# A decoder layer on one core: step 0's router weights by a selector product, and a new order from head 13 to step 5

## The chip, the cores and the metric

The kernel runs on one core of a Trainium2 chip. The metric is the device time of one execution in microseconds (us); the median of three runs of the kernel before is 631.54 us (630.58 to 633.2).

The engines are named as in the profile: PE is TensorE's matmul, PEld its weight load, DVE is VectorE, ACT is ScalarE, POOL is GpSimd, SP is SyncE, which here only issues DMAs. Each engine works through its own instructions in the order in which they are written; engines meet at semaphores.

## The reference, cut to what matters

x is 4 x 256 x 256 (1024 tokens of width 256), everything in fp32.

```python
x = layernorm(x + attention(x, W_Q, W_K, W_V, W_O))        # 16 heads of 128, causal
x = layernorm(x + mamba(ctx, z=x, ...))                     # 256 channels, 16 states, a scan over 256 positions
x = layernorm(x + ffn(x, ...))                              # 16 experts of 176, top 4, and a shared one of 704

# mamba: u, dt, B, C come from ctx alone; x enters at the end only
def step(state, inp):
    d, b, c, u = inp
    dA = exp(d[..., None] * A)
    state = state * dA + (d * u)[..., None] * b[:, None, :]
    return state, einsum('bdn,bn->bd', state, c)
y = (y + D * u) * silu(z)

# ffn
probs = softmax(x @ router_w.T);  vals, idx = top_k(probs, 4)
for each expert:  acc += w[:, None] * ((silu(x @ gw.T) * (x @ uw.T)) @ dw.T)
out = acc + sigmoid(x @ se_gate_w.T) * shared(x)
```

## The kernel before

The layer is one hand-ordered program. No scheduler moves anything: the order of each engine is the order of its code, and buffers are single or double, guarded by semaphores.

**Precision.** Each large matmul is three products (lines 1407 to 1409): every operand is split into a rounded part `_hi` and a remainder `_lo`, and hi x hi, lo x hi and hi x lo are summed in PSUM. ScalarE mostly makes `_hi` (a rounding copy), VectorE or GpSimd the `_lo` (a subtraction). For weights, GpSimd's `split` (lines 454, 456) makes both parts, or `lo_part` (line 654) the remainder alone where ScalarE has rounded.

**Heads.** The 16 attention heads come first (22 units before them, then pairs of heads; the last heads, 10 to 15, are taken in two halves of the tokens so that half A, tokens 0 to 511, is done before half B). Beside attention, which TensorE carries, the other engines run the state-space scan: for each of 16 states and two halves (j = 0 to 31) ScalarE makes the decay `da` (line 795), GpSimd the input `dbu` (line 505), VectorE the scan (`state`, line 1137) and the product with C (`stage`, line 1145), and a DMA queued by GpSimd adds that product to `y` (line 513). Two buffers of each serve in turn, so scan j makes way for decay and input of j + 2.

**Norm and router of half A** lie in heads 13 to 15: statistics on VectorE (`stats`, lines 1263 to 1271), rstd as a power on GpSimd (`norm_scale`, line 659), which VectorE waits for before it makes `nbias`; silu and norm on ScalarE (line 936); gating of `y` on VectorE (1280); TensorE adds the turned `y` (1598), the second norm follows, TensorE turns x2 (1607), makes the router's logits and turns them (1621); VectorE picks the top four (`route_shares`, `route_top`, lines 1295 to 1326); TensorE turns the weights into 20 groups x 512 tokens (1628), and ScalarE copies them to `w_groups` and stores them, each repeated, in memory (`w_blocks`, lines 973, 975). From there SP loads them for each tile of hidden units, spread over 128 partitions (`load_weights`, line 361).

**Steps.** The feed-forward layer runs over 28 tiles of 128 hidden units: in steps 0 to 5 two tiles each on half A, in steps 6 to 11 on half B, and from step 12 on one tile on both. A step has, for each of its two parts c: gate and up (TensorE, 12 products of 512 columns), silu (ScalarE, line 982), `hidden` = silu x up (VectorE, 1341, up read from PSUM), `weigh` = hidden x router weight (VectorE, 1349), its rounding `h_hi` (ScalarE, 989), its remainder `h_lo` (GpSimd, 665: the names q_lo and k_lo, whose buffers it uses), and `down` (TensorE, 24 products of 256 columns for both parts) into the accumulators `acc`. Before down of step 0, `acc` is opened anew (1416) and set to the residual (1332). Gate and up of a step wait for `hidden` of the step before.

In steps 0 to 5 half B is brought as far: its last scans 30 and 31, its sum, gating, second norm, x2 and router.

## Time and profile before

| | |
|---|---|
| Median of three runs | 631.54 us (630.58 to 633.2) |
| Profiled execution: its time, its span | 630.58 us, 628.7 us |
| TensorE busy (matmul) | 573.0 us, 91% of the span |
| VectorE, ScalarE, GpSimd busy | 427.7, 377.7, 427.9 us |
| Mean granted clock of TensorE | 0.976 of full |
| Chain that ended last | TensorE 61%, VectorE 16%, ScalarE 12% |

The busy line of TensorE in 40 equal slices is full but for the slices between the heads and the first steps, some 300 to 425 us from the start. A row of the timeline gives start, duration, engine, line, operation, tiles, count, and in brackets how long the engine was idle before it and what released it. "Granted clock" is a share of TensorE's full clock of 2.4 GHz.

### The profile page before, as it was taken

How to read it: one execution, taken by the hardware profiler on the slowest of the kernel's cores; microseconds unless marked ns; L12 is line 12 of the kernel's file. 1: busy time of each engine (PE TensorE's matmuls, PEld its weight loads, DVE VectorE, ACT ScalarE, POOL GpSimd, SP SyncE). 2: the span in 40 equal slices, each digit the busy share in tenths (PEclk: the TensorE clock that was granted, in tenths of full speed). 3: DMA queues.
4: the chain of work that ended last, by engine and by line, in shares of the span. 5: the costliest groups of instructions: out<-in, count | busy, mean ns of one | idle time of the engine just before them, and what ended most of it. 6: DMA issues, size and time to landing. Idle time of an engine off the chain costs nothing.

```text
span 628.7 us, 10479 instructions
## 1 busy us (share of the span) xinstructions
PE 573.0 (91%) x3588; PEld 503.0 (80%) x3588; DVE 427.7 (68%) x827; ACT 377.7 (60%) x880; POOL 427.9 (68%) x363
## 2 busy tenths in 40 slices
PE   6899898999999989999798765999999999999994
PEld 4658877988989889888698655878888888888884
DVE  3858899999898898998878973853333444433334
ACT  4789889777787777867877743464543332222222
POOL 5807965776888779873544868666887666666652
PEclk9989999999999999999989986999999999999998
DMA  6041373846847476573661576346543444343322
GB/s 239 1 151 60 84 175 81 185 87 145 180 110 172 108 172 162 140 169 79 168 171 37 142 184 154 103 143 163 150 146 99 110 116 116 107 108 106 108 57 67
DMA packets 40681, 79.45 MB, mean 126 GB/s; under 512 B 4564, under 2 KB 13148, under 8 KB 40508
## 3 DMA queue, kind: packets, MB, share of 16 engines
q1 hardware_dynamic: 35136, 60.64, 34.0%
q0 software_dynamic: 4880, 17.30, 14.2%
q10 hardware_dynamic: 620, 0.94, 0.7%
q8 instruction: 24, 0.39, 0.3%
q14 instruction: 21, 0.17, 0.1%
HBM read 59.47 MB, written 2.10 MB: 98 GB/s over the span
## 4 chain that ended last, share of the span: by engine, by line
PE 61%; DVE 16%; ACT 12%; issue 4%; DMA 3%; POOL 2%; SPq 0%; POOLq 0%; ACTq 0%; DVEq 0%
PE ring L1407 15%; PE ring L1408 14%; PE ring L1409 14%; PE acc L1407 5%; PE acc L1409 5%; PE acc L1408 5%; DVE state L1137 4%; ACT prob L789 2%; DMA y<-stage 2%; ACT prob L780 2%; DVE z_lo L1081 2%; ACT prob L787 2%; ACT prob L778 2%; DVE stage L1145 1%; DMA stage<-in_xT 1%
## 5 line engine op out<-in xcount | busy, mean ns | idle before, releaser
L1341 DVE TENSOR_TENSOR over_v_hi<-over_pT_hi,ring 128x512 f32<-128x512 f32 x56 | 38.4, 686 | 121.1 <-PE ring L1409 116.0
L505 POOL TENSOR_TENSOR dbu<-dtu,bc 128x1024 f32<-128x1024 f32 x32 | 81.4, 2546 | 23.4 <-DVE state L1137 22.0
L982 ACT ACTIVATE over_pT_hi<-ring 128x512 f32<-128x512 f32 x56 | 33.5, 599 | 97.0 <-PE ring L1409 95.2
L1407 PE MATMUL ring<-xT_hi,wqk_hi 128*128 128x512 f32 x208 | 84.0, 404 | 2.4 <-issue 1.5
L1408 PE MATMUL ring<-xT_lo,wqk_hi 128*128 128x512 f32 x208 | 82.1, 395 | 0.0
L1409 PE MATMUL ring<-xT_hi,wqk_lo 128*128 128x512 f32 x208 | 81.8, 393 | 0.0
L1137 DVE TENSOR_TENSOR_SCAN state<-da,dbu 128x1024 f32<-128x1024 f32 x32 | 77.0, 2407 | 0.9 <-ACT da L795 0.9
L1349 DVE TENSOR_TENSOR over_v_hi<-over_v_hi,over_v_lo 128x512 f32<-128x512 f32 x56 | 54.6, 979 | 12.8 <-DMA over_v_lo<-w_blocks 6.1
L1407 PE MATMUL ring<-xT_hi,over_u 128*128 128x512 f32 x144 | 58.4, 405 | 5.3 <-DVE over_v_hi L1341 5.1
L665 POOL TENSOR_TENSOR q_lo<-over_v_hi,q_hi 128x512 fp32r<-128x512 f32 x28 | 37.4, 1355 | 36.7 <-ACT q_hi L989 36.7
L513 POOL DMA_DIRECT2D y<-stage x32 | 28.7, 896 | 44.5 <-DVE stage L1145 22.8
L665 POOL TENSOR_TENSOR k_lo<-over_v_hi,k_hi 128x512 fp32r<-128x512 f32 x28 | 36.7, 1318 | 31.1 <-ACT k_hi L989 29.7
L1408 PE MATMUL ring<-xT_lo,over_u 128*128 128x512 f32 x144 | 57.7, 401 | 0.0
L1409 PE MATMUL ring<-xT_hi,over_u 128*128 128x512 f32 x144 | 57.6, 400 | 0.0
L1145 DVE TENSOR_TENSOR stage<-state,bc 128x1024 f32<-128x1024 f32 x32 | 55.2, 1724 | 0.1
L1407 PE MATMUL ring<-k_hi,q_hi 128*128 128x128 f32 (+1 forms) x128 | 38.9, 304 | 12.9 <-DVE z_lo L1081 10.9
L1407 PEld LDWEIGHTS ring<-xT_hi,wqk_hi 128*128 128x128 f32 x208 | 39.6, 190 | 13.7 <-issue 3.0
L1409 PEld LDWEIGHTS ring<-xT_hi,wqk_lo 128*128 128x128 f32 x208 | 39.5, 190 | 8.7
L1408 PEld LDWEIGHTS ring<-xT_lo,wqk_hi 128*128 128x128 f32 x208 | 39.6, 190 | 6.9
L795 ACT ACTIVATE da<-dt,a_neg 128x510 f32<-128x510 f32 x64 | 42.5, 716 | 3.1 <-DVE state L1137 3.1
L778 ACT ACTIVATE prob<-prob,smin 128x128 f32<-128x128 f32 x64 | 25.0, 391 | 26.1 <-DVE smin L1125 26.1
L1407 PE MATMUL acc<-wo_hi,q_hi 128*128 128x256 f32 x112 | 32.9, 294 | 6.9 <-POOL q_lo L665 6.9
(216 smaller groups left out, 1983.0 us busy)
## 6 DMA issues: line engine op xcount, KB each, us to landing
bc<-bc_dram SPq DMA_DIRECT2D x64, 256.0 KB, 4.4
y<-stage POOLq DMA_DIRECT2D x32, 512.0 KB, 7.0
over_v_lo<-w_blocks SPq DMA_DIRECT2D x16, 512.0 KB
over_v_lo<-w_blocks SPq DMA_DIRECT2D x24, 256.0 KB
wqk_raw<-in_wqk SPq DMA_DIRECT2D x18, 256.0 KB, 4.1
wv_raw<-in_wf SPq DMA_DIRECT2D x14, 256.0 KB, 3.1
wqk_raw<-in_wf SPq DMA_DIRECT2D x14, 256.0 KB, 2.7
dt<-in_wf SPq DMA_DIRECT2D x12, 256.0 KB, 3.2
```

What stands on the lines that cost most here:

```text
L505: pool.tensor_tensor(dbu[:, s % 2, :].rearrange("p (m t) -> p m t", t=CH), dtu[:, :, half * CH:(half + 1) * CH], b_all[:, s, :].unsqueeze( ...
L665: pool.tensor_tensor(h_lo[i][:, s], hidw[:, s], h_hi[i][:, s].bitcast(F32), ALU.subtract)\
L778: act.activation(prob[:, b, 0:P], prob[:, b, 0:P], ACT.Exp, bias=smin[:, b, 0:1], scale=-1.0, accum_out=ssum[:, b, 0:1]).then_inc(exp_done, 1)
L795: part = act.activation(da[:, s, 2 * m:2 * m + 2, 1:], dt[:, m, half * CH:(half + 1) * CH].rearrange("p (b s) -> p b s", s=SEQ)[:, :, 1:], ...
L982: act.activation(silu_g[:, s], bank(2 + 2 * c), ACT.Silu).then_inc(silu_d, 1)
L1137: dve.tensor_tensor_scan(state[:, s, :], da[:, s].rearrange("p b s -> p (b s)"), dbu[:, s, :], 0.0, ALU.mult, ALU.add).then_inc(scanned, 1)
L1145: dve.tensor_tensor(cstate[:, s % 2, :].rearrange("p (m t) -> p m t", t=CH), state[:, s % 2, :].rearrange("p (m t) -> p m t", t=CH), c_all ...
L1341: dve.tensor_tensor(hid[:, s], silu_g[:, s], bank(3 + 2 * c), ALU.mult).then_inc(hid_d, 1)
L1349: dve.tensor_tensor(hidw[:, s], hid[:, s], w_unit[i][:, s], ALU.mult).then_inc(hidw_d, 1)
L1407: pe.matmul(dst, lhs[0], rhs[0], start=start and n == 0, stop=False, skip_group_check=True)
L1408: pe.matmul(dst, lhs[0], rhs[1], start=False, stop=False, skip_group_check=True)
L1409: mm = pe.matmul(dst, lhs[1], rhs[0], start=False, stop=n == last, skip_group_check=True)
```

## The change

- **Step 0's weights.** GpSimd builds a 0/1 matrix `pick` (20 groups x 256 hidden units) at the start. TensorE multiplies it, behind gate and up (0, 1), with `w_groups` into the two PSUM banks that the norm of half A has left; `weigh_first` reads the weights there. The load of step 0's weights from memory goes; step 2's takes its place at once.
- **Splits.** The second pair of gate/up tiles (2 and 3) is rounded by ScalarE, GpSimd makes the remainder only; down tile 1 is split before scan input 31, not after.
- **Scans.** Decay 31 goes to a buffer of its own in `prob` (`last_da`), whose first column VectorE zeroes in head 15; so ScalarE makes it without waiting for scan 29. hidden(0, 0) comes ahead of scan 29, hidden(0, 1), step 0's weightings and the setting of `acc` ahead of scan 30. The router's top four go ahead of scan 29 too.
- **z's lower parts, nbias.** In head 13 VectorE makes z's lower parts before it waits for rstd (`norm_shift` is a part of its own), in head 14 k's.
- **The last sum.** Product 31 is added to `y` by VectorE (`add_last`) in step 2, no DMA.
- **Half B.** The turned y, x2, logits, and turned weights of half B come one gate-and-up later on TensorE; statistics, norm and router are moved to match on the other engines. GpSimd makes step 0's remainder `h_lo` first of its work after the heads.

```diff
 def w_count(step):
+    skipped = 32 * (1 - step % 2)
...
-                if step >= 2:
+                if step > 2:
                     sp.wait_ge(hidw_d, NC * (step - 1))
...
-            for step in range(2):
+            for step in (1, 2):
                 load_weights(step)
...
-                load_weights(step - 2)
+                if step > 4:
+                    load_weights(step - 2)
...
+            lo_h(0, 0)
             norm_scale(2, 1)
+            pool.wait_ge(up_f, NC)
+            for n in loads_of(2):
+                split_gate_up(n, False)
+            split_down(2, True)
             sum_part(2 * STATES - 2)
-            for n in loads_of(1):
-                split_down(n, True)
+            split_down(3, True)
...
-            make_da(1, 1, STATES - 1, 2 * STATES - 1)
+            act.wait_ge(last_zero, 1)
+            for m in range(DM):
+                part = act.activation(last_da[:, m, :, 1:],
+                                      dt[:, m, CH:].rearrange("p (b s) -> p b s", s=SEQ)[:, :, 1:],
+                                      ACT.Exp, scale=a_neg[:, m, STATES - 1:STATES])
+            part.then_inc(da_done, 1)
+            for n in loads_of(1):
+                round_gate_up(n)
...
+            def weigh_first(c):
+                s = slice(c * CH, (c + 1) * CH)
+                dve.wait_ge(hid_d, c + 1)
+                dve.wait_ge(w_first, c + 1)
+                dve.tensor_tensor(hidw[:, s], hid[:, s], acc_bank(0, c), ALU.mult).then_inc(hidw_d, 1)
...
+            def add_last():
+                dve.wait_ge(cmul, 2 * STATES)
+                dve.wait_ge(y_summed, 16 * (2 * STATES - 1))
+                whole = y[:, 1, :, :].rearrange("p m t -> p (m t)")
+                dve.tensor_tensor(whole, whole, cstate[:, 1, :], ALU.add).then_inc(y_whole, 1)
...
-                        if step == 4 and c == 0:
-                            route_shares(1)
+                        if step == 3 and c == 0:
+                            stats(1, 1, turned)
...
             gate_up(0, 1)
+            pe.wait_ge(groups_d, 1)
+            pe.wait_ge(pick_set, 3)
+            for c in range(NC):
+                pe.matmul(acc_bank(0, c), pick[:, c * P:(c + 1) * P], w_groups[:, 0:CH], start=True, stop=True)\
+                  .then_inc(w_first, 1)
             gate_up(1, 0)
-            pe.wait_ge(groups_d, 1)
+            pe.wait_ge(hidw_d, NC)
             open_acc(0, DK)
             gate_up(1, 1)
             for step in range(2, FULL0):
                 down(step - 2)
+                if step == 4:
+                    turn_x2(1)
+                gate_up(step, 0)
                 if step == 3:
                     turn_y(1)
...
-                gate_up(step, 0)
-                if step == 4:
-                    turn_logits(1)
...
-                if step == 3:
-                    turn_x2(1)
+                if step == 4:
+                    turn_logits(1)
```

VectorE in head 13, before, from k's lower parts and the statistics to the first masked scores:

```order
L1266 BN_AGGR mv<-stat 128x2 x2
L1269 TENSOR_SCALAR veps<-mv 128x4
L1271 SCALAR_TENSOR_TENSOR nbias<-mv,rstd 128x4
L1137 SCALAR_TENSOR_TENSOR state<-da,dbu 128x1024
L1081 TENSOR_TENSOR z_lo<-ring,z_hi 128x512 x2
```

The same place now:

```order
L1298 BN_AGGR mv<-stat 128x2 x2
L1301 TENSOR_SCALAR veps<-mv 128x4
L1105 TENSOR_TENSOR z_lo<-ring,z_hi 128x512 x2
L1308 SCALAR_TENSOR_TENSOR nbias<-mv,rstd 128x4
L1161 SCALAR_TENSOR_TENSOR state<-da,dbu 128x1024
```

z's two lower parts stand before the instruction that waits for rstd (`nbias`), and so before the scan.

VectorE from the end of the heads to step 1, before; `over_v_hi<-over_pT_hi,ring` is hidden, `over_v_hi<-over_v_hi,over_v_lo` the weighting, `state` a scan, `stage` a product with C, `acc<-x_res` the setting of the accumulators:

```order
L1271 SCALAR_TENSOR_TENSOR nbias<-mv,rstd 128x4
L1341 TENSOR_TENSOR over_v_hi<-over_pT_hi,ring 128x512
L1137 SCALAR_TENSOR_TENSOR state<-da,dbu 128x1024
L1341 TENSOR_TENSOR over_v_hi<-over_pT_hi,ring 128x512
L1145 TENSOR_TENSOR stage<-state,bc 128x1024
L1137 SCALAR_TENSOR_TENSOR state<-da,dbu 128x1024
L1145 TENSOR_TENSOR stage<-state,bc 128x1024
L1332 COPY acc<-x_res 128x1024
L1349 TENSOR_TENSOR over_v_hi<-over_v_hi,over_v_lo 128x512 x2
```

The same stretch now, from the second hidden of step 0 (the first stands ahead of scan 29, further up) to the weightings of step 1:

```order
L1387 TENSOR_TENSOR over_v_hi<-over_pT_hi,ring 128x512
L1393 TENSOR_TENSOR over_v_hi<-over_v_hi,acc 128x512 x2
L1378 COPY acc<-x_res 128x1024
L1308 SCALAR_TENSOR_TENSOR nbias<-mv,rstd 128x4
L1161 SCALAR_TENSOR_TENSOR state<-da,dbu 128x1024
L1387 TENSOR_TENSOR over_v_hi<-over_pT_hi,ring 128x512
L1169 TENSOR_TENSOR stage<-state,bc 128x1024
L1419 SCALAR_TENSOR_TENSOR state<-prob,dbu 128x1024
L1387 TENSOR_TENSOR over_v_hi<-over_pT_hi,ring 128x512
L1169 TENSOR_TENSOR stage<-state,bc 128x1024
L1400 TENSOR_TENSOR over_v_hi<-over_v_hi,over_v_lo 128x512 x2
```

Step 0's hidden, weighting (from `acc`, not `over_v_lo`) and the setting of `acc` stand before the scans 30 and 31; step 1's hidden stand between them and its weightings behind them.

GpSimd from scan input 31 (`dbu`) on, before; `y<-stage` are the sums' DMAs, `wo` and `dtu` belong to down tiles, `wqk_lo` to gate and up tiles:

```order
L505 TENSOR_TENSOR dbu<-dtu,bc 128x1024
L513 DMA y<-stage 128x1024
L454 TENSOR_SCALAR wo_hi<-inw 128x256
L456 TENSOR_TENSOR wo_lo<-inw,wo_hi 128x256
L659 TENSOR_TENSOR rstd<-veps,mhalf 128x4
L513 DMA y<-stage 128x1024
L454 TENSOR_SCALAR wo_hi<-dtu 128x256
L456 TENSOR_TENSOR wo_lo<-dtu,wo_hi 128x256
L454 TENSOR_SCALAR wo_hi<-dtu 128x256
L456 TENSOR_TENSOR wo_lo<-dtu,wo_hi 128x256
L654 TENSOR_TENSOR wqk_lo<-wqk_raw,wqk_hi 128x512
L654 TENSOR_TENSOR wqk_lo<-wv_raw,wqk_hi 128x512
```

Behind the last of these stood one more sum's DMA and then step 0's `q_lo`. Now:

```order
L511 TENSOR_TENSOR dbu<-dtu,bc 128x1024
L519 DMA y<-stage 128x1024
L671 TENSOR_TENSOR q_lo<-over_v_hi,q_hi 128x512 x2
L665 TENSOR_TENSOR rstd<-veps,mhalf 128x4
L660 TENSOR_TENSOR wqk_lo<-wqk_raw,wqk_hi 128x512
L660 TENSOR_TENSOR wqk_lo<-wv_raw,wqk_hi 128x512
L460 TENSOR_SCALAR wo_hi<-dtu 128x256
L462 TENSOR_TENSOR wo_lo<-dtu,wo_hi 128x256
L519 DMA y<-stage 128x1024
L460 TENSOR_SCALAR wo_hi<-dtu 128x256
L462 TENSOR_TENSOR wo_lo<-dtu,wo_hi 128x256
L671 TENSOR_TENSOR k_lo<-over_v_hi,k_hi 128x512 x2
```

Step 0's remainder `q_lo` now stands right behind the sum's DMA, ahead of rstd, the down splits and the gate and up remainders.

## Rows read from the trace of the kernel before

**Rows 1.** Waits of TensorE from 285 to 440 us: total, times, longest.

```profile
PE acc L1407 <- POOL q_lo L665: 6.9, 1, 6.9
PE ring L1407 <- DVE over_v_hi L1341: 5.1, 1, 5.1
...
PE acc L1628 <- DVE wr L1326: 2.6, 2, 1.5
...
PE acc L1598 <- DVE y L1280: 1.3, 1, 1.3
```

**Rows 2.** Stretches: length, busy of PE, PEld, DVE, ACT, POOL; clock, DMA, GB/s.

```profile
369.80:373.40 3.60, 3.60 (x9) 2.82 (x10) 3.60 (x3) 3.60 (x9) 0.00 (x0) 0.53 0.64 171
384.60:390.40 5.80, 5.79 (x26) 5.70 (x27) 2.94 (x3) 1.55 (x3) 4.05 (x3) 0.50 0.79 192
425.00:618.00 193.00, 193.00 (x1112) 169.41 (x1111) 76.14 (x93) 64.96 (x115) 132.95 (x135) 1.00 0.41 113
```

**Rows 3.** Timeline of TensorE: weights turned, step 3's gates, x2, down(2), logits.

```profile
361.32 0.61 PE L1628 MATMUL acc<-ident,wr 128*20 128x128 f32 x4 [1.50 <-DVE wr L1326]
...
401.81 0.48 PE L1407 MATMUL ring<-xT_hi,over_u 128*128 128x512 f32 x1
...
407.51 1.03 PE L1607 MATMUL acc<-ident,x_res 128*128 128x128 f32 x8
408.30 0.36 PE L1407 MATMUL acc<-wo_hi,q_hi 128*128 128x256 f32 x1
...
411.25 0.39 PE L1407 MATMUL acc<-xT_hi,rw_hi 128*18 128x512 f32 x1
```

**Rows 4.** Timeline of VectorE in heads 13 and 14.

```profile
306.71 0.76 DVE L1263 BATCH_NORM_STATS2 stat<-acc 128x6 f32<-128x256 f32 x2
...
309.92 0.16 DVE L1271 SCALAR_TENSOR_TENSOR nbias<-mv,rstd 128x4 f32<-128x4 f32 x1 [1.24 <-POOL rstd L659]
...
316.00 0.29 DVE L1123 CUSTOM_DVE_ANT_0 prob<-ring,mask 128x128 f32<-128x128 f32 x1 [0.64 <-PE ring L1409]
...
336.35 0.38 DVE L1271 SCALAR_TENSOR_TENSOR nbias<-mv,rstd 128x4 f32<-128x4 f32 x1 [1.23 <-POOL rstd L659]
```

**Rows 5.** Timeline of ScalarE from the last decay to half B's norm.

```profile
358.16 1.33 ACT L795 ACTIVATE da<-dt,a_neg 128x510 f32<-128x510 f32 x2 [3.15 <-DVE state L1137]
...
360.81 0.60 ACT L982 ACTIVATE over_pT_hi<-ring 128x512 f32<-128x512 f32 x1
...
369.17 1.93 ACT L936 ACTIVATE x_res<-acc,nbias,rstd 128x256 f32<-128x256 f32 x4 [4.24 <-DVE nbias L1271]
```

**Rows 6.** Line forms: ns least/median/most, first to last start, shape, count.

```profile
L1341 DVE TENSOR_TENSOR over_v_hi<-over_pT_hi,ring x56: 660/687/690, 369.1 to 614.7; 128x512 f32<-128x512 f32 x56
...
L1349 DVE TENSOR_TENSOR over_v_hi<-over_v_hi,over_v_lo x56: 675/876/1844, 378.2 to 615.4; 128x512 f32<-128x512 f32 x56
...
L665 POOL TENSOR_TENSOR q_lo<-over_v_hi,q_hi x28: 1270/1295/1740, 382.9 to 608.6; 128x512 fp32r<-128x512 f32 x28
```

**Rows 7.** The page's costliest groups: scan and product with C; two rows of C.

```profile
L1137 DVE TENSOR_TENSOR_SCAN state<-da,dbu 128x1024 f32<-128x1024 f32 x32 | 77.0, 2407 | 0.9 <-ACT da L795 0.9
...
L1145 DVE TENSOR_TENSOR stage<-state,bc 128x1024 f32<-128x1024 f32 x32 | 55.2, 1724 | 0.1
...
343.44 2.26 DVE L1145 TENSOR_TENSOR stage<-state,bc 128x1024 f32<-128x1024 f32 x1
...
372.44 1.22 DVE L1145 TENSOR_TENSOR stage<-state,bc 128x1024 f32<-128x1024 f32 x1
```

**Rows 8.** The chain of waits: four fp32 products of 512 columns, eight records.

```profile
30.69 3.56 PE ring L1506 x8
```

**Rows 9.** Step 8's weight load and weighting; the page's median of a broadcast load.

```profile
448.52 0.59 SPq L361 DMA_DIRECT2D over_v_lo<-w_blocks  x1
...
455.77 0.69 DVE L1349 TENSOR_TENSOR over_v_hi<-over_v_hi,over_v_lo 128x512 f32<-128x512 f32 x1 [2.97 <-DMA over_v_lo<-w_blocks]
...
bc<-bc_dram SPq DMA_DIRECT2D x64, 256.0 KB, 4.4
```

More of the change, by code:

```diff
@@ L1195, in pair_dve @@
                             route_shares(0)
+                            dve.memset(last_da[:, :, :, 0:1], 0.0).then_inc(last_zero, 1)
                         times_c(0, j, loads)
@@ L1346, in weigh @@
                 dve.wait_ge(ld_w[i], loads)
-                if not first:
-                    dve.wait_ge(hlo_d, NC * (step - 1) + c + 1)
+                dve.wait_ge(hlo_d, NC * (step - 1) + c + 1)
                 dve.tensor_tensor(hidw[:, s], hid[:, s], w_unit[i][:, s], ALU.mult).then_inc(hidw_d, 1)
```

106 lines of the change are left out of this document (69 added, 37 removed).

## The prediction

> **What bounds the kernel now.** I read the waits of TensorE first, then the stretches by clock, then the rows of the single engines around each wait. From 425 us to 618 us TensorE is busy for 193.0 of 193.0 us at full clock [rows 2]: whatever reaches 425 us earlier ends earlier by the same amount, as the last 10 us behind it are not touched. So only the waits before that count. Between 285 and 440 us they are few and long [rows 1]: 5.1 us for the first product of step 0 (hidden(0,0) on VectorE), 6.9 us for the lower half of its weighted product on GpSimd, 2.6 us in two waits for the router's weights (1.50 of them in step 0 [rows 3], so 1.1 in step 5) and 1.3 us for the gating. Behind the two long ones TensorE runs 3.6 us at a granted clock of 0.53 and 5.8 us at 0.50 [rows 2], which is near its lower level, 1.2 GHz: at that share of the full clock they lose 1.7 and 2.9 us. What can be had in steps 0 to 5 is 5.1 + 6.9 + 2.6 + 1.3 + 1.7 + 2.9 = 20.5 us.
>
> **Heads 13 and 14.** In head 13 VectorE stands 1.24 us for rstd, which GpSimd makes, and only behind it come the scan and the lower parts of z, for which TensorE's scores wait [rows 4]. Now the two z parts fill that 1.24 us, and as the scores then run earlier, the last mask no longer waits its 0.64 us. In head 14 k's lower parts fill 1.23 us of the same kind [rows 4]. VectorE, on which this stretch's exponentials and the next head hang, is ahead by 1.24 + 0.64 + 1.23 = 3.1 us. The bounds are 0 (ScalarE's own sequence holds) and 6 us (TensorE's pauses there go, with their slow clock); I take 3.1, as the rows on VectorE's own waits are the nearest.
>
> **Step 0, in the times of the trace before.** The out-projection ends at 361.32 - 1.50 = 359.8 us [rows 3]. ScalarE's last decay waited 3.15 us for a scan and started at 358.16; its new buffer waits for a memset alone, so it starts at 355.0. From its start to the end of the first silu took 3.25 us (360.81 + 0.60 - 358.16) [rows 5]; the two weight roundings that ScalarE takes over add about 1.1 (a plain activation of 512 columns is 0.60). Silu is ready at 359.4 and hidden(0,0), now ahead of the scan, at 360.1. From there VectorE runs a scan (2.41), a product with C (1.72) [rows 7], statistics (309.92 - 1.24 - 306.71 = 2.0 [rows 4]), hidden(0,1) and the two weightings, 0.69 each [rows 6]: 368.2. The weightings read PSUM for the router's weights, as hidden does, so hidden's row prices them; the bounds are 0.66 and 1.84, least and most of the two lines.
>
> TensorE runs beside it: the turn of the weights 0.5, then gate and up of 12 products, 2.85 each ((407.51 - 401.81) / 2 [rows 3]), with the two selector products between. These are full fp32; four fp32 products of 512 columns took 3.56 us [rows 8], so two cost 1.8, bounds 0.5 (as single passes) and 2.5 (first ones of a slow clock). It opens the accumulators at 368.2 where gate and up of step 1's first part would let it at 367.8, and is through the second part at 371.5 (0.4 for the opening). The load of step 0's weights through memory, its store and wait, is no longer in the path. The three instructions that build the selector stand among GpSimd's set-up, ahead of a wait for weights, and cost nothing; without that cover they would be some tenths of a microsecond on a 20-partition tile.
>
> Here the order of GpSimd counts. Before, the lower half of step 0's product stood behind two down splits, two gate lower parts and the last sum's DMA, and TensorE stood 6.9 us for it [rows 1]. Now it is first: rounding 0.6 on ScalarE and 1.30 on GpSimd [rows 6] make it 370.2, ahead of TensorE. The 20.5 us of waits and slow clock lose most of their causes.
>
> **What is late next.** VectorE now waits for rstd of half B behind that same lower part: 370.2 + 1.24, so 371.5. Behind it in its queue stand scan 30, hidden(1,0), C, the last scan, hidden(1,1), C and the weighting of step 1: 2.41 + 0.69 + 1.72 + 2.41 + 0.69 + 1.72 + 0.88 (twice) [rows 6, 7], that is 374.6 for hidden(1,0), 379.4 for hidden(1,1) and 382.9 for the end. TensorE runs down(0), 2.95 (411.25 - 408.30 [rows 3]), to 374.5; gate and up of step 2 to 377.5; then it stands 1.9 us for hidden(1,1). Down(1) stands 1.6 us for rounding and lower half of the weighting at 382.0 and ends at 386.9. GpSimd then has its second lower half (385.2), two down parts of half that width, some 0.7 each, and two gate parts of the width of a lower half, 1.30 [rows 6]: 387.9 and 389.2; gate and up (3,0) stand 1.0 us. Gating lies beside it, and the added whole sum (one pass of 1024 columns, as C: 1.72, bounds 1.22 and 2.26 [rows 7]) too; its cover is the wait for GpSimd, and without it it would cost all of its length. TensorE turns y, runs gate and up (3,1) and down(2) to 398.4.
>
> There one larger wait forms. The loads of step 3's weights stand in SP's queue behind the two raw loads that wait for GpSimd's gate part at 389.2. Such a load was issued at 448.52 and its weighting released at 455.77 [rows 9]: 7.25 us. So the weighting (3,0) starts at 396.7, and statistics of half B are queued right behind it: 0.88 + 2.0 + 1.24 + 0.2 and four norms of ScalarE, 1.93 [rows 5], make x2 ready at 403.0. TensorE is there at 398.4 and stands 4.6 us; a stop of 5.1 us was followed by 1.7 us of loss to the slow clock, the row nearest to it. Bounds for this stop: 0 (it lands in the 4.4 us that a broadcast of the same size from memory took [rows 9], with quicker C products) and 7.
>
> **The sum.** Before, x2 was turned at 407.51 with down(2) still to run, 2.95; now at 403.0 with down(2) done. 4.5 + 2.95 + the 1.1 of step 5's router wait (covered, since its turn now stands behind a gate and up) - 1.7 = 6.9, and 3.1 of heads 13 and 14: 10.0 us. That makes 620.6 against the profiled execution's 630.58. The median of the runs, 631.54, stands 1.0 above, so 621.6. C products at their shortest (1.22 instead of 1.72 [rows 7], two of them in the chain) and a load nearer to 4.4 than 7.25 take 3 to 4 us more. I take a little under half of that: **620.0 us**; this case's own range is 616.5 to 623.5.
>
> **A rule that speaks against it.** Hidden, whose second input is in PSUM, took 660 to 690 ns in all of its 56 rows; the weighting, of the same shape with both inputs in SBUF, took 675 to 1844 [rows 6]. The Trainium skill (SBUF — State Buffer, "Who interferes with whom") says that a VectorE instruction with two SBUF inputs and a GpSimd instruction that reads SBUF share a port under an exclusive lock, so that the later one waits. The trace agrees with that for the old weights. By that rule the weighting from PSUM escapes the lock, and the denser VectorE and GpSimd queues of steps 1 to 3 meet it more often; the second rival prices this from rows.
>
> **The rivals.**
> 1. The stop at x2 doesn't form: the weights land early, or TensorE itself is later there. For it speaks the 4.4 us of the other broadcast; against it that this load, like the one of 7.25 us, follows raw loads in the same queue. It gives back 4.6 + 1.7: 621.6 - 6.3 = 615.3, down to 612 with the shorter rows.
> 2. The two queues block each other: the two weightings at 1.84 instead of 0.88 and the lower halves at 1.74 instead of 1.30, and C at 2.26 [rows 7] instead of 1.72 (twice): 1.9 + 0.9 + 1.1 = 3.9; where half of the 3.1 of heads 13 and 14 is lost as well, to ScalarE's own sequence, 5.5. It ends at 625.5 to 627.
> 3. Slower: the loads of the weights come to set the pace of steps 2 to 11. Each two steps make a ring: weighting, rounding, two lower halves, down parts, gate parts, load: 0.9 + 0.6 + 2.6 + 1.5 + 2.6 + 7.25 = 15.5 us, against 17.3 us that TensorE needs for two steps (4 of 2.85 and 2 of 2.95). It decides from a landing of over 9 us, where the transfers are crowded. At 12 us each step is 1.5 us longer, over ten steps 15 us: 636. Against it: the row of 7.25 is from such a crowded step, and TensorE stands nowhere from 425 us on.
> 4. The change moves waits without removing them, since the selector products are themselves held by the copy of the router's weights on ScalarE: 628 to 632.
>
> **How the numbers follow.** The forecast 0.50, rival 1 0.24, rival 2 0.14, rival 4 0.06, rival 3 0.06. The range of 8 in 10 goes from rival 1's lower rows to just past rival 2: 612.5 to 627.5. About 0.5%, 3.2 us, is what a measurement can tell from no change: faster means under 628.4. The forecast, rival 1 and most of rival 2 are there: 0.87; the rest of rival 2 and most of rival 4 within: 0.07; rival 3 and a part of rival 4 slower: 0.06.
>
> **What would show it.** Right, if TensorE's waits for hidden and for the lower half of step 0 are gone, if the accumulators open within 1 us of the gate and up before them, if VectorE has no wait over 0.3 us for rstd in heads 13 and 14, if the largest wait left between 345 and 425 us is the one for x2 (3 to 6 us) with the weighting (3,0) released by a load, and if TensorE stays full afterwards. Wrong, if the slow clock covers more than 6 us after 345 us, if a scan's partner on GpSimd is late, or if steps 6 to 12 show waits of TensorE.

## The result, and the profile after

The changed kernel takes 625.36 us (median of five runs, 624.81 to 628.72); the kernel before, run beside it on the same chip, 633.2 us. The ratio is 0.990, with a 95% interval of 0.987 to 0.993: about 6.4 us faster by this ratio of all runs (the two medians lie 7.8 us apart), where 620.0 us, some 11.5 us less than the median then known, was forecast. The time lies in the range of 612.5 to 627.5 us; the gain by the ratio is a little over half of the forecast one. Two later measurements of the same kernel gave 0.990 (0.985 to 0.994) and 0.991 (0.988 to 0.995).

The waits of TensorE from 285 to 440 us, in the profiled execution of 624.81 us (span 623.0 us): total, times, longest.

```profile
PE acc L1666 <- ACT x_res L951: 2.9, 1, 2.9
PE ring L1466 <- DVE over_v_hi L1387: 2.6, 1, 2.6
PE acc L1657 <- DVE y L1326: 1.7, 3, 0.8
PE ring L1466 <- DVE v_lo L1105: 1.7, 1, 1.7
PE ring L1466 <- POOL over_u L660: 1.7, 1, 1.7
...
PE acc L1466 <- POOL k_lo L671: 1.2, 1, 1.2
...
PE acc L1687 <- DVE wr L1372: 0.5, 1, 0.5
```

The two long waits of [rows 1], 6.9 us for the first lower half and 5.1 us for hidden(0,0), are gone. What stands instead was mostly forecast by place: x2 (2.9, forecast 4.6), hidden of step 1 (2.6, for hidden(1,0); 1.9 were forecast for hidden(1,1)), the lower half of step 1 (k_lo, 1.2, forecast 1.6), a lower part of step 3's gates (over_u, 1.7, forecast 1.0). The 1.7 us for the turned y and the wait for v_lo (1.7, at 323.9 us) had no term in the sum, and of step 5's router wait, which was counted as covered, 0.5 us are left. The same in stretches (length; busy time of PE, PEld, DVE, ACT and POOL; granted clock, DMA share, GB/s):

```profile
345.00:385.00 40.00, 33.95 (x185) 26.62 (x184) 35.08 (x58) 24.50 (x52) 32.65 (x28) 0.96 0.69 157
376.00:379.00 3.00, 2.37 (x6) 1.90 (x7) 3.00 (x3) 1.93 (x4) 1.26 (x3) 0.54 0.49 135
385.00:425.00 40.00, 33.42 (x198) 27.87 (x199) 26.42 (x55) 20.57 (x41) 28.57 (x24) 1.00 0.39 111
425.00:612.00 187.00, 187.00 (x1078) 164.16 (x1078) 69.05 (x90) 62.02 (x111) 131.58 (x133) 1.00 0.41 114
```

From 425 us on TensorE is as full as in [rows 2]; it is further in its work there. The clock falls to 0.54, near the lower level, behind the 2.6 us stop for hidden, and stays at 1.00 from 385 to 425 us, though TensorE stood 2.9 us for x2 there. That is so in this profile alone. In the two later profiles of the same kernel, and in one of it with GpSimd's first split held back (under "The start"), the stop for x2, 2.6 to 2.9 us, is followed by a slow stretch (the second profile, then the one with the hold):

```profile
404.00:410.00 6.00, 4.74 (x18) 3.93 (x19) 2.97 (x3) 5.25 (x12) 4.14 (x4) 0.72 0.56 164
```

```profile
401.00:406.00 5.00, 4.94 (x19) 4.18 (x20) 1.86 (x3) 4.03 (x10) 2.81 (x2) 0.66 0.62 170
```

At these shares of the full clock 1.7 us are lost in each.

VectorE in the same trace, hidden(0,0), the weightings of step 0, half B's shift, scan 30, the added whole sum, the gating and the weighting (3,0), from the timeline:

```profile
358.82 0.69 DVE L1387 TENSOR_TENSOR over_v_hi<-over_pT_hi,ring 128x512 f32<-128x512 f32 x1 [0.55 <-ACT over_pT_hi L997]
...
366.35 1.27 DVE L1393 TENSOR_TENSOR over_v_hi<-over_v_hi,acc 128x512 f32<-128x512 f32 x2
...
371.36 1.26 DVE L1308 SCALAR_TENSOR_TENSOR nbias<-mv,rstd 128x4 f32<-128x4 f32 x1 [1.80 <-POOL rstd L665]
372.54 3.46 DVE L1161 TENSOR_TENSOR_SCAN state<-da,dbu 128x1024 f32<-128x1024 f32 x1
...
388.57 2.29 DVE L1315 TENSOR_TENSOR y<-y,stage 128x1024 f32<-128x1024 f32 x1
390.89 4.56 DVE L1326 TENSOR_TENSOR y<-y,x_res 128x256 f32<-128x256 f32 x4
...
398.79 0.69 DVE L1400 TENSOR_TENSOR over_v_hi<-over_v_hi,over_v_lo 128x512 f32<-128x512 f32 x1 [2.74 <-issue]
```

Then GpSimd (the two lower halves of step 0; two gate parts, tiles 6 and 7), SP's queue (two raw loads, then the weights of step 3) and TensorE (selector products, accumulators opened, x2 turned):

```profile
367.77 2.55 POOL L671 TENSOR_TENSOR q_lo<-over_v_hi,q_hi 128x512 fp32r<-128x512 f32 x2 [1.15 <-ACT q_hi L1004]
...
388.06 3.94 POOL L660 TENSOR_TENSOR over_u<-dt,over_u 128x512 fp32r<-128x512 f32 x2
```

```profile
389.80 2.56 SPq L347 DMA_DIRECT2D dt<-in_wf  x2
392.46 1.22 SPq L366 DMA_DIRECT2D over_v_lo<-w_blocks  x2
```

```profile
362.54 1.98 PE L1750 MATMUL acc<-w_groups,pick 20*128 20x512 f32 x4
...
367.67 0.62 PE L1475 MATMUL acc<-ident_b 128*128 128x128 bf16 x8
...
405.23 1.09 PE L1666 MATMUL acc<-ident,x_res 128*128 128x128 f32 x8 [2.88 <-ACT x_res L951]
```

Up to the shift of half B at 371.4 us the chain runs as worked out, or a little ahead. Behind it rows of VectorE and GpSimd that lie beside each other take longer: the scan 3.46 us where 2.41 was taken from [rows 7], the two gate parts 3.94 where 2.6 was taken from [rows 6]. The load of step 3's weights goes out only behind them, at 392.46, the weighting (3,0) starts after a wait of 2.74 us, and x2 comes late. For this wait the profile shows no release (`issue`); that it is for the load, the experiment with an early load shows.

**An offset that the change doesn't make.** To compare the two traces, a mark is needed ahead of the first changed instruction. The wait of TensorE for q's lower parts beside the turned probabilities, just in front of head 13's statistics, is one. Kernel before, then changed kernel, TensorE's timeline:

```profile
301.95 0.55 PE L1459 MATMUL ring<-ident,prob 128*128 128x128 f32 x3 [0.92 <-DVE q_lo L1083]
```

```profile
305.22 0.55 PE L1518 MATMUL ring<-ident,prob 128*128 128x128 f32 x3 [0.92 <-DVE q_lo L1107]
```

The mark stands at 301.95 us before and at 305.22 us after: all work ahead of it is in both kernels, but for the selector's three set-up instructions, and it takes 3.3 us longer. From the mark to the end of the span it is 628.7 - 301.95 = 326.75 us before and 623.0 - 305.22 = 317.78 after: 9.0 us less, where the sum in the prediction had 10.0. So most of this profile's miss stands ahead of the mark. The experiments ask three things: whether the offset is chance, which parts of the change make the 9 us, and what x2 waits for.

### The profile page after: what moved, and what is told of

Read it like the earlier page. It is cut to its first block, busy times and chain, and to the rows that moved or that the text cites. A ratio compares the mean times of both kernels' runs of the same rounds, so it can differ in the third digit from the quotient of the medians.

```text
span 623.0 us, 10498 instructions
## 1 busy us (share of the span) xinstructions
PE 573.4 (92%) x3592; PEld 500.4 (80%) x3592; DVE 430.4 (69%) x829; ACT 377.5 (61%) x882; POOL 429.8 (69%) x363
## 4 chain that ended last, share of the span: by engine, by line
PE 54%; DVE 19%; ACT 15%; issue 6%; POOL 3%; DMA 1%; SPq 0%; POOLq 0%; ACTq 0%; DVEq 0%
PE ring L1466 13%; PE ring L1467 12%; PE ring L1468 12%; DVE state L1161 5%; PE acc L1466 4%; PE acc L1468 4%; PE acc L1467 4%; ACT prob L795 2%; ACT prob L804 2%; DVE stage L1169 2%; ACT prob L793 2%; ACT prob L802 2%; DVE z_lo L1105 2%; DVE pT_lo L1105 2%; ACT q_hi L755 1%
## 5 line engine op out<-in xcount | busy, mean ns | idle before, releaser
L1161 DVE TENSOR_TENSOR_SCAN state<-da,dbu 128x1024 f32<-128x1024 f32 x31 | 77.8, 2511 | 1.0 <-ACT da L810 1.0
L1400 DVE TENSOR_TENSOR over_v_hi<-over_v_hi,over_v_lo 128x512 f32<-128x512 f32 x54 | 46.6, 866 | 18.0 <-DMA over_v_lo<-w_blocks 10.4
L1169 DVE TENSOR_TENSOR stage<-state,bc 128x1024 f32<-128x1024 f32 x32 | 57.1, 1784 | 0.1
L810 ACT ACTIVATE da<-dt,a_neg 128x510 f32<-128x510 f32 x62 | 41.1, 716 | 0.0
L1466 PE MATMUL acc<-wo_hi,z_hi 128*128 128x256 f32 x128 | 36.5, 285 | 0.0
```

What stands on the lines that cost most here:

```text
L810: part = act.activation(da[:, s, 2 * m:2 * m + 2, 1:], dt[:, m, half * CH:(half + 1) * CH].rearrange("p (b s) -> p b s", s=SEQ)[:, :, 1:], ...
L1161: dve.tensor_tensor_scan(state[:, s, :], da[:, s].rearrange("p b s -> p (b s)"), dbu[:, s, :], 0.0, ALU.mult, ALU.add).then_inc(scanned, 1)
L1169: dve.tensor_tensor(cstate[:, s % 2, :].rearrange("p (m t) -> p m t", t=CH), state[:, s % 2, :].rearrange("p (m t) -> p m t", t=CH), c_all ...
L1400: dve.tensor_tensor(hidw[:, s], hid[:, s], w_unit[i][:, s], ALU.mult).then_inc(hidw_d, 1)
L1466: pe.matmul(dst, lhs[0], rhs[0], start=start and n == 0, stop=False, skip_group_check=True)
```

## The experiments

Ratios are to the kernel before, run in the same batch on the same chip; "mark" is the place above, "stretch" the span from the mark to the end.

### The two kernels again

> The changed kernel once more, unaltered. In its first profile the score wait of head 13's neighbour (first transposes of head 12/13) stands at 305.22 us where the kernel before has it at 301.95: 3.3 us later, in work that the change does not touch; from there to the end it is 9.0 us shorter. Theory A (chance of an execution): the offset at that place scatters, and this profile may have it anywhere from 301 to 307 us, while the stretch from there to the end stays at 317.8 us. Theory B (a cost of the change itself, from the selector's tile or its three instructions in the set-up): the place is at 305.2 +- 0.4 again. Time 624.5 to 628.5 us by both.

> The kernel before once more, unaltered. Theory A: the place that stood at 301.95 us may stand anywhere from 301 to 307 us, and the stretch behind it stays at 326.8 us. Theory B: 301.95 +- 0.4 again. Time 630.5 to 634.9 us by both, ratio 1.000 +- 0.003.

> The changed kernel a third time, unaltered. Its first two profiles had the place in front of head 13 at 305.22 and 305.37 us, with the lower parts of x ready at 16.9 and 17.1 us; five other programs had it at 301.9 to 303.5, ready at 13.5 to 14.9 (one at 16.7, and the place at 302.3). If the late start belongs to this program, 305.2 +- 0.5 and over 16 us again; if it is chance of an execution, anything from 301.9 to 305.5. From the place to the end 317.8 to 318.6 by both; ratio 0.990 +- 0.003.

The changed kernel: 0.990 and 0.991; marks at 305.37 and 306.16 us, stretches of 318.6 and 320.0 us. The kernel before: 0.9985 (0.996 to 1.001), mark at 301.90, stretch 327.1. So the changed kernel starts late in each of its three profiles, by 3.3 to 4.2 us, but not always in one place: in the third the lower parts of x were ready at 14.6 us instead of 16.9, and the time went between 220 and 240 us, where the clock was at 0.91 (busy time and clock of that stretch, changed kernel, third profile):

```profile
220.00:240.00 20.00, 16.92 (x115) 15.26 (x115) 17.30 (x30) 13.81 (x38) 15.26 (x12) 0.91 0.63 159
```

Neither theory holds as written: the late start recurs with this program, and what makes it late varies. The stretch, meanwhile, is 317.8 to 320.0 against 326.8 to 327.1: 7 to 9 us less.

### Heads 13 and 14 alone

> The kernel before with the reordering of heads 13 and 14 alone (z's lower parts ahead of the first normalization's shift, the shift of head 14 behind k's lower parts). Main theory: VectorE's waits for rstd go and the out-projection ends 3.8 us earlier counted from the place at 301.95 us (59.36 - 3.8 - 1.5 for the weights turned); the step 0 chain hangs on the last scan and so moves with it: 3.1 to 3.8 us in all, 627 to 628.5 us, ratio 0.9935 to 0.995. Rival: ScalarE's own sequence and the last scan hold step 0, the gain shows in TensorE's waits of 5.1 and 1.5 us instead, and the total falls by under 1 us.

```diff
 # kernel before
                     if a == 13:
                         stats(0, 0, out_proj)
+                        for c in range(NC):
+                            lo_qk(z_lo, z_hi, gb + z + c, hbase + hz + c, c)
+                        norm_shift(0, 0)
+                    elif a == 14:
+                        norm_shift(0, 1)
```

Ratio 0.9953 (0.993 to 0.998), 3.0 us; mark 301.91, stretch 323.8, that is 3.0 to 3.3 us less than in the two profiles of the kernel before. The main theory's 3.1 to 3.8 us is met at its lower edge. The gain is made ahead of step 0: TensorE's two long waits are as long as in [rows 1] (its waits from 306 to 440 us):

```profile
PE acc L1418 <- POOL q_lo L665: 6.9, 1, 6.9
PE ring L1418 <- DVE over_v_hi L1352: 5.6, 1, 5.6
```

### The selector alone, and the order without the selector

> The kernel before with the selector alone: two selector products between gate and up of step 0 and step 1, the weighting of step 0 from PSUM ahead of the copy that sets the accumulators, the loads of step 0's weights left out; all queues else in the order of before. If selector and order need each other: hidden(0,0) still stands behind the last scan but one and the shift of half B, TensorE still waits 5 us for it and 5 to 6.9 us for the lower half; 0 to 1.3 us won, 631 to 633 us, ratio 0.998 to 1.000. Rival, the selector alone is worth the 6 to 7 us which its removal cost: ratio 0.989 to 0.991.

> The changed kernel with step 0's router weights through memory as before (the selector is built but its two products are left out, the weighting of step 0 waits for the load of its weights), everything else as changed. If the path through memory was a link of the chain: the copy of the groups at 360, its store and the load put the weighting of step 0 at 370 to 373 us instead of 366.4; 3 to 6 us are lost, 628 to 631 us, ratio 0.995 to 1.000. Rival, the reordering did it all: VectorE's later wait of 1.8 us for rstd hides most of it, under 1.5 us are lost, ratio 0.990 to 0.992.

```diff
 # mem_weights, against the changed kernel: TensorE, then VectorE
-            pe.wait_ge(pick_set, 3)
-            for c in range(NC):
-                pe.matmul(acc_bank(0, c), pick[:, c * P:(c + 1) * P], w_groups[:, 0:CH], start=True, stop=True)\
-                  .then_inc(w_first, 1)
             gate_up(1, 0)
-            pe.wait_ge(hidw_d, NC)
...
-                dve.wait_ge(w_first, c + 1)
-                dve.tensor_tensor(hidw[:, s], hid[:, s], acc_bank(0, c), ALU.mult).then_inc(hidw_d, 1)
+                dve.wait_ge(ld_w[0], w_count(0))
+                dve.tensor_tensor(hidw[:, s], hid[:, s], w_unit[0][:, s], ALU.mult).then_inc(hidw_d, 1)
...
 # before_pick, against the kernel before: VectorE (the products as above, between gate_up(0, 1) and gate_up(1, 0))
-            set_acc(0)
             for c in range(NC):
-                weigh(0, c, 0, w_count(0), True)
+                weigh_first(c)
+            set_acc(0)
```

The selector alone (gate and up (1, 1) also goes ahead of the opening of the accumulators here): 1.003 (1.000 to 1.006), mark 301.63, stretch 327.0. Nothing is won. The rest of the change without the selector (the loads of all steps' weights stand in their old order again): 1.001 (0.999 to 1.003), stretch 326.0, though it holds the 3 us of the heads. Together the two give 0.990. Why, the traces show. With the selector alone TensorE's waits only move (from 306 to 440 us):

```profile
PE acc L1424 <- POOL q_lo L669: 5.5, 1, 5.5
...
PE ring L1424 <- DVE over_v_hi L1352: 3.2, 1, 3.2
```

Hidden(0,1) and the weightings still stand behind two scans and two products with C. Without the selector the new order puts everything of half B behind a weighting that waits 8.9 us for its load, issued at 364.18 (VectorE, then SP's queue, then TensorE's waits of the kernel without the selector):

```profile
363.42 0.67 DVE L1385 TENSOR_TENSOR over_v_hi<-over_pT_hi,ring 128x512 f32<-128x512 f32 x1
373.02 1.29 DVE L1391 TENSOR_TENSOR over_v_hi<-over_v_hi,over_v_lo 128x512 f32<-128x512 f32 x2 [8.93 <-DMA over_v_lo<-w_blocks]
```

```profile
364.18 3.40 SPq L365 DMA_DIRECT2D over_v_lo<-w_blocks  x4
```

```profile
PE acc L1464 <- POOL q_lo L669: 8.6, 1, 8.6
PE acc L1655 <- DVE y L1324: 4.3, 2, 3.9
```

The weighting starts at 373.0 where it was 366.4; the 370 to 373 us expected was met, the loss of 3 to 6 us was more: 7 us. The load took about 9 us, more than the 7.25 of [rows 9].

### The load of step 3's weights

> The changed kernel with the load of step 3's router weights issued ahead of the two raw gate and up loads of step 5, not behind them. Main theory: the weighting (3,0), which waited 2.74 us for a load issued at 392.46, is released by data that landed before; the statistics queued behind it on VectorE run 2.7 us earlier and TensorE's wait of 2.88 us for x2 falls under 0.5: 2.4 us less than the changed kernel, ratio 0.986 against the kernel before (0.990 for the changed one). Rival 1: x2 is then held by another link (rstd on GpSimd behind the second lower half), the wait stays over 1.5 us and the gain is under 1 us. Rival 2: the later raw loads hold step 5's lower parts on GpSimd and TensorE stands there instead: no gain.

```diff
             for step in range(4, STEPS):
+                if step == 5:
+                    load_weights(3)
                 for n in loads_of(step):
                     load_gate_up(n)
-                if step > 4:
+                if step > 5:
                     load_weights(step - 2)
```

Ratio 0.982 (0.979 to 0.986), 621.4 us. SP now issues the load at 387.82, the weighting (3,0) waits for nothing, and TensorE's wait for x2 falls from 2.9 to 0.2 us (SP, VectorE, and TensorE's waits from 390 to 430 us):

```profile
387.82 1.22 SPq L366 DMA_DIRECT2D over_v_lo<-w_blocks  x2
```

```profile
395.36 0.69 DVE L1402 TENSOR_TENSOR over_v_hi<-over_v_hi,over_v_lo 128x512 f32<-128x512 f32 x1
```

```profile
PE acc L1668 <- ACT x_res L953: 0.2, 1, 0.2
```

Both rivals fall. The stretch is 316.6 us; the gain in time, 0.8% where 0.4% was expected, is more than the 2.7 us of the wait, but the mark stands elsewhere too (303.0), in work that the edit doesn't touch. The pair with GpSimd's first split held back, reported under "The start", has its marks almost level, 300.98 us without the early load and 301.13 with it: there the stretch falls from 318.8 to 315.1 us, 3.7 us, and the ratio from 0.986 to 0.981. 2.7 us of it are the wait for x2. The rest goes with the place of a slow stretch that loses 1.7 us in both: without the early load it stands behind the stop for x2, with it behind hidden(1,0), where it takes up a wait of 1.3 us for hidden(1,1). So 2.7 to 3.7 us, 0.4 to 0.6%, are the load's own.

### VectorE's order in step 1

> The changed kernel with the early load of step 3's weights, and hidden(1,0) moved into VectorE's wait of 1.8 us for rstd, hidden(1,1) and the weighting of step 1 moved ahead of the last scan and its product with C. If VectorE's queue of work sets TensorE's waits for hidden (2.6) and for the second lower half (1.2): both go, the weighting of step 1 starts about 3.8 us earlier, the last product with C ends at the same time, and 1.5 to 3 us are won (ratio 0.978 to 0.980). Rival: the added last sum and the gating stand behind GpSimd's parts or come 0.7 us later than now, and TensorE waits for y and x2 as much as it did for hidden: within 0.7 us of the early load alone (0.982).

```diff
 # against the kernel with the early load
             set_acc(0)
+            hidden(1, 0)
             norm_shift(1, 2)
             scan(0, 2 * STATES - 2)
-            hidden(1, 0)
             times_c_of(2 * STATES - 2)
+            hidden(1, 1)
+            for c in range(NC):
+                weigh(1, c, 1, w_count(1))
             ...                                      # last scan
-            hidden(1, 1)
             times_c_of(2 * STATES - 1)
-            for c in range(NC):
-                weigh(1, c, 1, w_count(1))
```

Ratio 0.983 (0.980 to 0.986): no more than with the early load alone. The stretch is 314.7 us, 1 to 2 us less, with the mark at 303.5; but with the split held back the same reordering makes the stretch 1.2 us longer (315.1 to 316.2). No gain is shown. The wait moved rather than went (TensorE, 306 to 440 us):

```profile
PE acc L1468 <- POOL k_lo L673: 3.8, 1, 3.8
...
PE ring L1468 <- DVE over_v_hi L1389: 1.1, 1, 1.1
```

The rival's "within 0.7 us" holds for the time (621.1 against 621.4 us), though by another wait than it named.

### The last sum by a DMA again

> The changed kernel with step 3's weights loaded early and the last sum of the state products added by a DMA again (issued on GpSimd ahead of its second lower half), not on VectorE. The sum on VectorE took 2.29 us, where 1.72 had been counted and held to lie in a wait. If its length is in the chain to x2: the gating follows the DMA, which lands 6.9 us after its issue at 382 us; the gating starts at 389 to 390 and not at 390.2, GpSimd's second lower half is 0.5 to 0.9 us later: within 1 us of the early load alone, ratio 0.980 to 0.984. Rival, the transfer is the later: gating from 392 us, TensorE waits 2 to 3 us more for y: ratio 0.985 to 0.988.

```diff
 # against the kernel with the early load: VectorE, then GpSimd
-                    add_last()
...
+                if step == 2:
+                    sum_part(2 * STATES - 1)
```

Ratio 0.986 (0.983 to 0.989), against 0.982 and 0.983 with the early load: the ratio is the rival's, but the intervals overlap. In the profile the gating starts at 390.72 us, between the two forecasts and 0.6 us later than with the early load; the wait for y grows from 1.7 to 2.6 us, not by 2 to 3, the one for the second lower half from 1.2 to 2.4, the one for step 3's gates (1.7) is gone, and the stretch, 316.3 us, lies between the 315.8 and 316.6 of the two programs with the early load. That the sum on VectorE gains time is not shown. TensorE's wait for y, and beside it one weighting on VectorE and what GpSimd did in its time:

```profile
PE acc L1657 <- DVE y L1327: 2.6, 2, 2.3
```

```profile
383.99 5.48 DVE L1401 TENSOR_TENSOR over_v_hi<-over_v_hi,over_v_lo 128x512 f32<-128x512 f32 x1 [0.29 <-POOL k_lo L673]
```

```profile
382.29 2.80 POOL L673 TENSOR_TENSOR k_lo<-over_v_hi,k_hi 128x512 fp32r<-128x512 f32 x2
384.76 1.01 POOL L662 TENSOR_TENSOR wo_lo<-wo_raw,wo_hi 128x256 fp32r<-128x256 f32 x1
385.46 1.00 POOL L662 TENSOR_TENSOR wo_lo<-inw,wo_hi 128x256 fp32r<-128x256 f32 x1
386.15 2.77 POOL L662 TENSOR_TENSOR over_u<-dt,over_u 128x512 fp32r<-128x512 f32 x2
```

### The start

> The kernel before with one unused tile of the selector's size at the selector's place, so that every tile allocated behind it stands at the address that it has in the changed kernel; nothing else. In three profiles of the kernels without the selector the first lower parts of x took 3.1 us on VectorE and the place in front of head 13 stood at 301.9 us; in three with it 6.7, 6.7 and 4.5 us, and 305.2, 305.4 and 303.0 us. Theory of addresses: the lower parts of x take over 4 us here too, the place stands at 303 to 305.5 us, and the time is 1 to 3 us above the kernel before (ratio 1.002 to 1.005). Rival (semaphores, the length of the program or the set-up instructions): 3.1 us, 301.9 us, ratio 1.000.

> The changed kernel with the early load of step 3's router weights, and the selector's tile allocated behind all others, so that the others stand where they do in the kernel before. Theory of addresses: lower parts of x 3.1 us, the place in front of head 13 at 301.9 us, 1 to 3 us less than with the early load alone (ratio 0.978 to 0.981). Rival: over 4 us and 303 to 305.5 us as before, ratio 0.982.

> The changed kernel with GpSimd's first split of v's weights held until VectorE has finished the four lower parts of x. If the collision of the two engines at 11 to 17 us makes the start late: lower parts of x ready at 13.3 to 13.6 us, the place in front of head 13 at 302 to 302.8 us, ratio 0.985 to 0.986, 2.5 to 3 us less than the changed kernel. Rival, the slow stretches of TensorE's clock before 100 us or GpSimd's later convolution make it late: the place stays at 304 us or more, ratio 0.989 to 0.991.

> The kernel before with GpSimd's first split of v's weights held behind VectorE's lower parts of x. In four of its five profiled relatives those parts were ready at 13.5 to 13.7 us anyhow. If the hold pays only where the two engines collide (the changed kernel): place in front of head 13 at 301 to 302 us, time the kernel before, ratio 0.997 to 1.001. Rival, the hold pays everywhere, or the start of the kernel before varies too in the timed runs: 2 to 3 us less, ratio 0.995 to 0.996.

> The changed kernel with step 3's weights loaded early and GpSimd's first split of v's weights held behind the lower parts of x. The early load alone had 0.982 and 0.983 with the place in front of head 13 at 303.0 and 302.0 us. If the two gains add (the hold only moves the start): place at 301 to 301.4, span 617 to 618 us, ratio 0.979 to 0.981. Rival, the hold's 0.986 against the changed kernel's 0.990 was chance: ratio 0.982 to 0.984.

> All three changes to the changed kernel together: step 3's weights loaded early, hidden(1,0), hidden(1,1) and the weighting of step 1 ahead in VectorE's queue, and GpSimd's first split of v's weights behind the lower parts of x. From the place in front of head 13 to the end 314.7 us as with the first two; the place at 302 to 302.8 instead of 303.5: a span of 616.7 to 617.5 us, ratio 0.980 to 0.982. Rival: the start doesn't move, span 618.2, ratio 0.983.

```diff
 # before_tile, against the kernel before
+        spare = sb("spare", [GROUPS, NC * P])
...
 # wload_picklast, against the kernel with the early load: the tile allocated last
-        pick = sb("pick", [GROUPS, NC * P])
         ...
         over_pT_hi = sb("over_pT_hi", [P, 3 * CH])
+        pick = sb("pick", [GROUPS, NC * P])
...
 # the four "xfirst" kernels: GpSimd, ahead of the first split of v's weights
             pool.wait_ge(ld_wv, 16)
+            pool.wait_ge(x_lo_s, DK * NC)
             split(wv_raw[:, :], wv_hi[0], wv_lo[0], wv_h, wv_s, 1)
```

Addresses alone don't make the late mark. The unused tile gave 0.9995 (0.996 to 1.003) and a mark at 302.3, though the lower parts of x took 6.7 us there, as that theory wanted. The selector's tile placed last had its mark at 301.95, as that theory wanted too, but lower parts of 4.4 us and 0.983 (0.980 to 0.987), as the early load alone. Nor is the selector's set-up, since the kernel with the selector alone has its mark at 301.6. What does differ at the start are VectorE's four lower parts of x beside GpSimd's first split of v's weights (kernel before, changed kernel, changed kernel with that split held back; VectorE's timeline, then GpSimd's of the first two):

```profile
10.40 3.14 DVE L1066 TENSOR_TENSOR xT_lo<-stage,xT_hi 128x512 fp32r<-128x512 f32 x4 [10.40 <-ACT xT_hi L735]
```

```profile
10.22 6.68 DVE L1090 TENSOR_TENSOR xT_lo<-stage,xT_hi 128x512 fp32r<-128x512 f32 x4 [10.22 <-ACT xT_hi L750]
```

```profile
10.72 2.66 DVE L1091 TENSOR_TENSOR xT_lo<-stage,xT_hi 128x512 fp32r<-128x512 f32 x4 [10.72 <-ACT xT_hi L751]
```

```profile
11.92 1.08 POOL L454 TENSOR_SCALAR wv_hi<-wv_raw 128x512 fp32r<-128x512 f32 x1 [1.42 <-DMA wv_raw<-in_wv]
```

```profile
11.30 0.62 POOL L460 TENSOR_SCALAR wv_hi<-wv_raw 128x512 fp32r<-128x512 f32 x1 [0.41 <-DMA wv_raw<-in_wv]
12.01 1.60 POOL L462 TENSOR_TENSOR wv_lo<-wv_raw,wv_hi 128x512 fp32r<-128x512 f32 x1
13.76 2.60 POOL L478 TENSOR_TENSOR dbu<-dbu,dt 128x1024 f32<-128x1024 f32 x1
```

Before, v's weights land 0.6 us later and the four parts take 3.14 us; after, three GpSimd operations in a row lie beside them, and they take 6.68 us, more than twice as long; undisturbed, 2.66. With the hold the changed kernel's mark stands at 300.98 us, earlier than the 302 to 302.8 expected, and its ratio is 0.986 (0.983 to 0.989); the kernel with the early load has 301.1 and 0.981 (0.978 to 0.984), the one with VectorE's order as well 301.4 and 0.9785 (0.975 to 0.982), the kernel before 300.1 and 0.998 (0.995 to 1.001). In each of the four pairs the mark is earlier than without the hold, by 0.8 to 5.2 us, and the time is lower, by at most 0.5%; but the intervals of each pair overlap, the kernel before gains 1.8 us in its profile too, and the kernel with the unused tile collided just as much (lower parts ready at 16.7 us) with a mark only 0.3 us late. Nor is the collision most of the delay in the changed kernel's first profile: when TensorE turns the first head's probabilities, at 42.99 us against 42.16 before, it is 0.8 us behind, and at 86.65 against 83.86 us it is 2.8 behind; from 60 to 80 us its clock was at 0.91, the kernel before's at 1.00. So the hold goes with an earlier mark; that the collision is a cause of the late start is likely and not shown, and why the changed program meets it, and slow stretches of the clock ahead of the mark, more often than the kernel before, stays open.

The kernel with all three edits has the lowest median, 619.42 us; the one without VectorE's order, 619.59 us, can't be told from it. Its mark came earlier than the 302 to 302.8 expected and its stretch, 316.2, longer than the 314.7.

## Why the prediction missed in size

In times since the mark, the forecast's less the 3.1 us of the heads (mark 301.95 in its times):

| event | forecast | measured |
|---|---|---|
| hidden(0,0) done | 55.0 | 54.3 |
| weightings of step 0 done | 63.1 | 62.4 |
| lower half of step 0 done | 65.1 | 65.1 |
| rstd of half B there | 66.4 | 66.1 |
| weighting of step 1 done | 77.8 | 78.4 |
| gate parts of step 3 done | 84.1 | 86.8 |
| weighting (3,0) starts | 91.6 | 93.6 |
| x2 ready | 97.9 | 100.0 |
| end of the span | 316.7 | 317.8 |

**The step that failed first: the unchanged part was taken as unchanged.** The sum was made against an execution whose first 302 us were kept. In the changed kernel they took 305 to 306 us in three profiles. That is 3.3 of the 4.3 us by which the profiled span missed (623.0 against 618.7). In the two later profiles the start has 3.4 and 4.2 us of 5.3 and 7.5, the stretch the rest. The prediction had one profile to go by; in five of the kernel before and of its close relatives the mark stays within 301.6 to 302.3, so more of them would have given no warning. Why the start is longer stays open.

**The second: GpSimd's two gate parts of step 3 were sized at 1.30 each and took 3.94 together.** They were priced as alone, while the added sum and the gating, 2.29 and 4.56 us, lie beside them: their cover was counted, the mutual slowing wasn't. With the sum on a DMA again, and VectorE held at one weighting beside them, the same two parts took 2.77. The raw loads that wait for these parts held SP's queue 2.6 us longer, the load behind them took 6.3 us instead of 7.25 (392.46 to 398.79), and 2.1 us were left at x2. The early load showed this path: with it ahead of the raw loads, x2's wait went. The sum came out only 1.0 us short in this stretch by luck: the slow clock priced at 1.7 us behind the stop for x2 didn't come in this profile, which had one behind hidden(1,0) instead, while 0.5 us of step 5's router wait, counted as covered, were left (2.1 - 1.7 + 0.5 = 0.9). In the next two profiles the 1.7 us came, and the stretch was 318.6 and 320.0 us, 1.9 and 3.3 over the forecast.

**Third, the choice below the sum.** 620.0 was taken instead of 621.6 for shorter rows. The load was shorter (6.3 us), the products with C only a little (1.59 and 1.60, not 1.22); the scan (3.46), the gate parts and the sum (2.29 for 1.72) were longer.

**What held.** Heads 13 and 14: forecast 3.1, alone 3.0 to 3.3, and VectorE's shifts have no wait before them any more, 1.24 and 1.23 in [rows 4]:

```profile
313.18 0.17 DVE L1308 SCALAR_TENSOR_TENSOR nbias<-mv,rstd 128x4 f32<-128x4 f32 x1
...
336.73 0.37 DVE L1308 SCALAR_TENSOR_TENSOR nbias<-mv,rstd 128x4 f32<-128x4 f32 x1
```

On TensorE two waits for z's lower parts, which [rows 1] leaves out and the prediction doesn't name, fall to 0.5 us (kernel before, 285 to 440 us):

```profile
PE ring L1407 <- DVE z_lo L1081: 5.0, 2, 3.4
```

The new wait of 1.7 us for v_lo there wasn't foreseen; it is in the kernel with the heads alone too. The selector products took 1.98 where 1.8 was forecast, the accumulators open right behind the weighting, the lower half of step 0 is as forecast to 0.1 us, and the largest wait left is the one for x2, with the weighting (3,0) waiting for its load. It is 2.9 us, just under the 3 to 6 named and 1.7 less than the 4.6 of the sum, though x2 came 2.1 us later than forecast: TensorE came there 3.8 us later, 97.1 us behind the mark and not 93.3. That the load through memory "is no longer in the path" was the largest claim; with that load put back the kernel lost 7 us.

**The rivals.** Rival 1 (no stop at x2) is not what happened, but the early load makes it so: 2.7 us of wait go. Its other half, that TensorE itself is later there, did happen in part. Rival 2, the blocking queues, was given 0.14 as a case of its own; slowing of that kind came, and some 2 us of it are left at x2, but not on the rows that it priced: the weightings of step 1 took 1.28 us for two, the lower halves 2.5 for two, the products with C 1.6 each, and the scan, the gate parts, the sum and the gating were slow instead. Rival 3 (loads setting the pace) did not happen: TensorE is busy 187.00 of 187.00 us. Rival 4 did not either; but the two halves of the change, each alone, end about where it says (632.2 and 632.8 us), by another cause than the one it names.

**The rule of the port.** The Trainium skill (SBUF — State Buffer, "Who interferes with whom") has VectorE instructions with two SBUF inputs and GpSimd's SBUF reads exclude each other, and says that it is the order of issue that decides who blocks. These traces agree with the first: hidden, with one input in PSUM, stays at 0.65 to 0.69 us everywhere in them, while the weighting with both inputs in SBUF once took 5.48 us, ending about when GpSimd's row of six subtractions did (383.99 to 389.47, against 382.29 to 388.92). They don't bear out the second there: the last four of the six start behind the weighting by the timeline, and end before it. The weightings from PSUM took 1.27 us for two. In the changed kernel that shows nothing of the rule, since GpSimd did no subtraction in that time (366.35 to 367.62); in the kernel with the selector alone they took 1.27 too (376.93 to 378.20), with one subtraction of GpSimd beside the first of them (376.02 to 377.59).

## What to carry to other kernels

A chain that crosses two engines with full queues is priced by rows in which both are busy, not by the median of quiet rows: what was mis-sized in the changed stretch was mostly one engine's work beside the other's. Where a DMA queue serves several consumers in order, look for what each load is really waiting for: moving one issue ahead of two others' waits, a three-line edit, took about 3 us off the stretch, beside the 7 to 9 of the whole change. And before a whole-run difference is credited to a change, put a mark ahead of the first changed instruction in both traces; here 3 us of a 9 us gain were lost ahead of the mark, where all but three set-up instructions are the same.

## What the runs showed that was not expected

Two halves of a change were each worth nothing (1.003 and 1.001) and 0.990 together: without the new order the weightings stay behind two scans, without the selector all of half B stays behind a load. A 0.69 us operation of VectorE took 4.8 us more beside a row of GpSimd operations. And the clock did not fall after each stop of TensorE, nor after the same stop each time: behind 2.61 us for hidden(1,0) it was at 0.54 for 3 us in the first profile of the changed kernel and at 1.00 in the second, behind the stop for x2 (2.88 and 2.76 us) it was the other way round.
